# Replicas for tiles 4 to 7 issued earlier, and all head products of tiles 1 to 6 on GpSimd, in a two-layer conditioned transformer

**Profiler page.** One profiled execution on the slowest core, in us unless ns is written; L12 is line 12 of the kernel. 1 busy time (PEld: TensorE's weight loads), 2 busy tenths in 40 slices (PEclk: granted clock), 3 DMA queues, 4 the chain that ended last, 5 costly groups with the idle time before them and its releaser, 6 DMA issues.

```text
span 180.0 us, 5484 instructions
## 1 busy us (share of the span) xinstructions
PE 159.1 (88%) x2200; PEld 121.7 (68%) x2205; DVE 142.5 (79%) x409; ACT 99.6 (55%) x207; POOL 103.4 (57%) x176
## 2 busy tenths in 40 slices
PE   7999989539995999999999979998979889996993
PEld 2566648426794678878889748866848756874772
DVE  7655391087484999999998999999999999999611
ACT  3174758117668577688767784935835326451210
POOL 8310150021364484799699789699699598581100
PEclk9999999955899999999999999999999999999999
DMA  5981555999995000000000000000000000000010
GB/s 140 240 278 28 125 148 150 249 313 227 230 226 114 0 4 4 2 4 0 4 18 4 0 4 2 4 0 5 16 0 4 0 16 5 0 0 0 20 49 16
DMA packets 8284, 11.92 MB, mean 66 GB/s; under 512 B 1475, under 2 KB 6979, under 8 KB 8259
## 3 DMA queue, kind: packets, MB, share of 16 engines
q1 hardware_dynamic: 8004, 11.50, 25.7%
q10 hardware_dynamic: 254, 0.07, 0.2%
HBM read 10.76 MB, written 0.81 MB: 64 GB/s over the span
## 4 chain that ended last, share of the span: by engine, by line
PE 54%; DVE 22%; POOL 6%; issue 5%; ACT 5%; SPq 3%; DMA 3%; ACTq 0%; DVEq 0%
PE banks L1426 12%; PE banks L1357 6%; PE banks L1438 6%; DVE bank_d L849 4%; DVE s L826 3%; PE banks L1447 3%; POOL pq L275 3%; SPq L297 3%; PE banks L1459 3%; PE banks L1341 3%; POOL pa L283 3%; DMA MOD<-kept 3%; PE banks L1329 3%; PE banks L1410 2%; DVE pa L283 2%
## 5 line engine op out<-in xcount | busy, mean ns | idle before, releaser
L393 POOL TENSOR_TENSOR rstd<-ve,mhalf 128x1 f32<-128x1 f32 x32 | 18.5, 580 | 55.4 <-DVE ve L752 55.2
L275 POOL TENSOR_TENSOR pq<-QKV 128x288 f32<-128x288 f32 x56 | 43.0, 801 | 6.5 <-ACT QKV L578 6.5
L283 POOL TENSOR_TENSOR pa<-P,QKV 128x288 f32<-128x288 f32 x44 | 37.4, 880 | 3.6 <-ACT P L582 3.3
L1426 PE MATMUL banks<-xmT,w1m 128*128 128x128 f32 (+1 forms) x160 | 32.3, 284 | 1.2 <-ACT xmT L526 1.1
L1426 PE MATMUL banks<-xmT,rest 128*128 128x128 f32 (+1 forms) x160 | 30.9, 275 | 0.0
L1426 PEld LDWEIGHTS banks<-xmT,w1m 128*128 128x128 f32 (+1 forms) x160 | 22.6, 180 | 5.2 <-issue 1.6
L1438 PE MATMUL banks<-w,hT 128*128 128x144 f32 (+1 forms) x160 | 23.0, 292 | 1.0 <-ACT xmT L526 0.4
L1426 PEld LDWEIGHTS banks<-xmT,rest 128*128 128x128 f32 (+1 forms) x160 | 23.4, 181 | 0.0
L826 DVE TENSOR_REDUCE s<-pq 128x64 f32<-128x576 f32 x32 | 23.1, 732 | 0.3 <-POOL pq L275 0.3
L1438 PEld LDWEIGHTS banks<-w,hT 128*128 128x128 f32 (+1 forms) x160 | 20.5, 190 | 4.0 <-ACT hT L589 1.5
L849 DVE TENSOR_REDUCE bank_d<-pa 128x36 f32<-128x576 f32 x32 | 23.0, 739 | 0.0
(11 more groups left out here) (99 smaller groups left out, 324.4 us busy)
## 6 DMA issues: line engine op xcount, KB each, us to landing
MOD<-kept SPq DMA_DIRECT2D x16, 216.0 KB, 6.2
MOD<-kept SPq DMA_DIRECT2D x16, 108.0 KB, 4.0
wa<-in_wa SPq DMA_DIRECT2D x4, 270.0 KB, 5.4
MOD<-kept SPq DMA_DIRECT2D x20, 54.0 KB, 4.4
w<-in_dn SPq DMA_DIRECT2D x2, 360.0 KB, 6.3
w1m<-in_up SPq DMA_DIRECT2D x2, 288.0 KB, 5.8
out<-X SPq DMA_DIRECT2D x8, 72.0 KB, 1.6
X<-in_x SPq DMA_DIRECT2D x1, 432.0 KB, 7.0
```

The source lines that it names most:

```text
L275: return engine.tensor_tensor(pq[:, hs], q.unsqueeze(2).broadcast_to([P, n, H, HD]), k.unsqueeze(1).broadcast_to([P, n, H, HD]), ALU.mult)
L283: return engine.tensor_tensor(pa[:, hs], p.unsqueeze(2).broadcast_to([P, n, HD, H]), v.unsqueeze(1).broadcast_to([P, n, HD, H]), ALU.mult)
L393: nc.gpsimd.tensor_tensor(of(rstd[i], t)[:], of(ve[i], t)[:], mhalf[:], ALU.pow).then_inc(S[f"rstd{i}"], 1)
L1426: last = mm(dst, w1[i][k][:, m * P:m * P + cols], of(xmT[xi], t)[:, k, :], start=k == 0, stop=k == KC - 1)
```

**Starting point.**

- time, median of 3: 183.83 us (183.53 to 184.0)
- profiled execution: 182.08 us, its span 180.0 us
- busy PE, DVE, ACT, POOL: 159.1, 142.5, 99.6, 103.4 us
- DMA: 11.92 MB
- chain that ended last: PE 54%, DVE 22%, POOL 6%, issue 5%, ACT 5%, SPq 3%, DMA 3%

**Task.**

```python
# layer 0: causal attention over the 32 positions, 16 heads of 9
mod = silu(c) @ Wa + ba
sh_msa, sc_msa, g_msa, sh_mlp, sc_mlp, g_mlp = split(mod, 6, axis=1)
x = x + g_msa[:, None] * attn(modulate(ln(x), sh_msa, sc_msa))
x = x + g_mlp[:, None] * (silu(modulate(ln(x), sh_mlp, sc_mlp) @ W1 + b1) @ W2 + b2)

# layer 1: "attention" among the 16 heads of each position
ada = silu(c) @ ada_w + ada_b            # split in six as above
q, k, v = (modulate(layernorm(x), shift_msa, scale_msa) @ qkv_w + qkv_b).reshape(n, t, 3, 16, 9)
attn = softmax(einsum('nthd,ntkd->nthk', q * scale, k))
x = x + gate_msa * (einsum('nthk,ntkd->nthd', attn, v) @ proj_w + proj_b)   # heads transposed first
x = x + gate_mlp * (gelu(modulate(layernorm(x), shift_mlp, scale_mlp) @ fc1_w + fc1_b) @ fc2_w + fc2_b)
```

**Patch.**

- On SyncE's queue, `replicate(sp, 0, 4, TILES)` goes from behind `keep(sp, 1)` and the replicas of stages 1 and 2 to right behind `replicate(sp, 0, 2, 4)`.
- The first value piece of each tile from 1 to 6 (`value_products(t, 0)`) goes from VectorE to GpSimd. Tile 0 keeps two score and two value pieces on VectorE, tile 7 too.
- The memset of `rest1` goes from VectorE to GpSimd.
- `rstd1`, `rstd2` and `rstd3` have two buffers instead of one.
- The program order on all four compute engines and the banks in `HOME` are drawn anew; the work itself is the same. The calls of `keep_at_work` hold 23 matmuls instead of 25.

Cut to its core:

```diff
-    "V": (6, 1, 1, 2, 0, 2, 5, 3),
...
+    "V": (5, 0, 5, 4, 5, 0, 3, 0),
...
@@ -328,6 +328,7 @@
             sp.dma_start(w2[0][:].rearrange("p m n -> p (m n)"), src["dn0"]).then_inc(load["dn0"], 16)
             keep(sp, 0)
             replicate(sp, 0, 2, 4)
+            replicate(sp, 0, 4, TILES)
             replicate(sp, 1, 1, 2)
             sp.dma_start(wqkvm[:], src["qkv1"]).then_inc(load["qkv1"], 16)
             sp.wait_ge(S["zeros1"], 1)
@@ -335,7 +336,6 @@
             keep(sp, 1)
             replicate(sp, 1, 2, 4)
             replicate(sp, 2, 0, 1)
-            replicate(sp, 0, 4, TILES)
             sp.dma_start(wp1[:].rearrange("p j n -> p (j n)"), src["wp1"]).then_inc(load["wp1"], 16)
             replicate(sp, 2, 1, 2)
             sp.dma_start(w1m[1][:], src["up1"]).then_inc(load["up1"], 16)
@@ -376,6 +376,7 @@
 
             def rest_of_setup():
 
+                nc.gpsimd.memset(rest1[:], 0.0).then_inc(S["zeros1"], 1)
                 for ap in (ctx1, y1):
...
@@ -408,87 +409,93 @@
             rest_of_setup()
             inverse_root(1, 0)
             inverse_root(2, 0)
-            inverse_root(0, 1)
             pool.wait_ge(S["rstd0"], 3)
             inverse_root(3, 0)
+            inverse_root(0, 1)
             pool.wait_ge(S["rstd0"], 4)
             inverse_root(4, 0)
             pool.wait_ge(S["rstd0"], 5)
             inverse_root(5, 0)
-            pool.wait_ge(S["rstd0"], 6)
-            inverse_root(6, 0)
             inverse_root(0, 2)
             inverse_root(1, 1)
+            inverse_root(6, 0)
+            pool.wait_ge(S["rstd0"], 7)
+            inverse_root(7, 0)
+            score_products(0, 0)
             score_products(0, 1)
-            score_products(0, 0)
-            inverse_root(7, 0)
             inverse_root(1, 2)
             value_products(0, 2)
             inverse_root(2, 1)
             value_products(0, 3)
+            score_products(1, 3)
             score_products(1, 2)
-            score_products(1, 3)
             score_products(1, 1)
             score_products(1, 0)
+            value_products(1, 2)
             inverse_root(2, 2)
             inverse_root(3, 1)
             value_products(1, 3)
-            value_products(1, 2)
             value_products(1, 1)
+            value_products(1, 0)
             inverse_root(0, 3)
+            score_products(2, 1)
...
@@ -873,10 +881,9 @@
             statistics(1, 0)
             variance(1, 0)
             variance_eps(1, 0)
-            clear_values(1)
-            nc.vector.memset(rest1[:], 0.0).then_inc(S["zeros1"], 1)
             centre(1, 0)
             modulate(1, 0)
+            clear_values(1)
             causal_max(0)
             causal_shift(0)
             statistics(2, 0)
@@ -885,233 +892,228 @@
             variance(2, 0)
             dve.wait_ge(S["stats0"], 4)
             statistics(4, 0)
-            dve.wait_ge(S["var0"], 3)
+            dve.wait_ge(S["stats0"], 5)
+            statistics(5, 0)
             variance(3, 0)
-            dve.wait_ge(S["var0"], 4)
+            variance_eps(2, 0)
+            causal_sum_inverse(0)
+            causal_context(0)
+            statistics(6, 0)
             variance(4, 0)
-            statistics(5, 0)
-            dve.wait_ge(S["stats0"], 6)
-            statistics(6, 0)
-            causal_sum_inverse(0)
+            variance_eps(3, 0)
+            centre(2, 0)
+            dve.wait_ge(S["stats0"], 7)
+            statistics(7, 0)
+            dve.wait_ge(S["cen0"], 3)
+            centre(3, 0)
             variance(5, 0)
-            causal_context(0)
-            statistics(7, 0)
-            variance_eps(2, 0)
-            dve.wait_ge(S["ve0"], 3)
-            variance_eps(3, 0)
-            dve.wait_ge(S["ve0"], 4)
-            variance_eps(4, 0)
             gate(0, 0)
+            dve.wait_ge(S["var0"], 6)
             variance(6, 0)
             residual(0, 0)
+            variance_eps(4, 0)
             statistics(0, 1)
+            dve.wait_ge(S["ve0"], 5)
+            variance_eps(5, 0)
             variance(0, 1)
             variance_eps(0, 1)
-            variance_eps(5, 0)
-            centre(2, 0)
             centre(0, 1)
+            modulate(2, 0)
             modulate(0, 1)
-            modulate(2, 0)
-            variance(7, 0)
             causal_max(1)
             causal_shift(1)
-            centre(3, 0)
-            modulate(3, 0)
             centre(4, 0)
-            variance_eps(6, 0)
-            dve.wait_ge(S["ve0"], 7)
-            variance_eps(7, 0)
-            centre(5, 0)
-            modulate(4, 0)
-            dve.wait_ge(S["xm0"], 5)
-            modulate(5, 0)
-            centre(6, 0)
             gate(0, 1)
             causal_sum_inverse(1)
             residual(0, 1)
+            variance_eps(6, 0)
+            centre(5, 0)
             causal_context(1)
             statistics(0, 2)
+            modulate(3, 0)
             variance(0, 2)
+            centre(0, 2)
             variance_eps(0, 2)
-            centre(0, 2)
+            variance(7, 0)
+            modulate(4, 0)
             modulate(0, 2)
-            modulate(6, 0)
-            centre(7, 0)
             gate(1, 0)
             residual(1, 0)
             statistics(1, 1)
             variance(1, 1)
+            variance_eps(7, 0)
             variance_eps(1, 1)
             centre(1, 1)
             causal_max(2)
             modulate(1, 1)
             causal_shift(2)
+            centre(6, 0)
+            modulate(5, 0)
+            dve.wait_ge(S["xm0"], 6)
+            modulate(6, 0)
             score_products(0, 2)
             score_products(0, 3)
+            sum_scores(0, 0)
+            causal_sum_inverse(2)
+            sum_scores(0, 3)
+            causal_context(2)
+            sum_scores(0, 1)
...
@@ -1462,41 +1461,43 @@
 
             direct(1)
             transpose_norm(0, 0)
-            keep_at_work(psum[0], 2)
+            keep_at_work(psum[1], 2)
             values(0)
             queries_keys(0)
             modulation(0)
+            keep_at_work(psum[0], 1)
+            causal_scores(0)
             transpose_norm(1, 0)
-            causal_scores(0)
-            queries_keys(1)
-            keep_at_work(psum[2], 2)
+            pe.wait_ge(S["act_mod0"], 1)
+            direct_second()
             transpose_probs(0)
             values(1)
             weigh_values(0)
-            direct_second()
+            queries_keys(1)
+            pe.wait_ge(S["act_v"], 2)
             transpose_context(0)
-            keep_at_work(psum[0], 2)
+            keep_at_work(psum[1], 2)
             project0(0)
             modulation(1)
+            pe.wait_ge(S["dve_x0"], 1)
             causal_scores(1)
+            pe.wait_ge(S["act_mod1"], 1)
             transpose_norm(0, 1)
             transpose_norm(2, 0)
             hidden(0, 0)
-            pe.wait_ge(S["dve_s"], 2)
+            transpose_probs(1)
             values(2)
-            transpose_probs(1)
             mlp_out(0, 0)
             weigh_values(1)
             queries_keys(2)
+            pe.wait_ge(S["act_v"], 3)
             transpose_context(1)
-            pe.wait_ge(S["act_v"], 3)
             transpose_norm(3, 0)
             project0(1)
             pe.wait_ge(S["pe_xT0"], 4)
             transpose_norm(4, 0)
             transpose_norm(0, 2)
             causal_scores(2)
-            pe.wait_ge(S["dve_x0"], 2)
             qkv1(0)
             transpose_norm(1, 1)
             pe.wait_ge(S["dve_s"], 3)
...
```

More of the change, by code:

```diff
@@ L626, in _ @@
             copy_context(2)
+            exp_heads(0)
             copy_queries(3)
-            exp_heads(0)
             spread_values(4)
+            copy_norm(1, 2)
+            spread_keys(4)
             copy_norm(5, 0)
-            copy_norm(1, 2)
+            act.wait_ge(S["act_q"], 4)
             copy_queries(4)
-            spread_keys(4)
             copy_qkv(1)
@@ L637, in _ @@
             copy_probs(3)
+            silu_hidden(2)
             exp_causal(4)
-            silu_hidden(2)
+            spread_keys(5)
             copy_probs(4)
@@ L948, in _ @@
             causal_shift(2)
+            centre(6, 0)
+            modulate(5, 0)
+            dve.wait_ge(S["xm0"], 6)
+            modulate(6, 0)
             score_products(0, 2)
             score_products(0, 3)
-            sum_scores(0, 2)
[L952 to L957, removed]
+            sum_scores(0, 0)
[3 more added lines that the diff above has]
+            sum_scores(0, 1)
+            sum_scores(0, 2)
+            heads_max(0, 2)
             gate(1, 1)
@@ L962, in _ @@
             heads_shift(0)
+            centre(1, 2)
+            gate(2, 0)
             variance_eps(1, 2)
-            gate(2, 0)
-            centre(1, 2)
             residual(2, 0)
+            heads_sum(0)
+            statistics(2, 1)
+            heads_sum_inverse(0)
             modulate(1, 2)
-            statistics(2, 1)
+            variance(2, 1)
```

(346 more changed lines are left out.)

142 lines of the change are left out of this document (71 added, 71 removed), and 28 rows, old and new, of the table HOME.

**Outcome.** New time over old: 0.9616, so faster.

The kernel after takes 177.17 us (median), the kernel before 183.92 us beside it: 6.8 us less, ratio 0.9616 with a 95% interval of 0.9564 to 0.9668. The profiled execution took 176.81 us, its span is 175.0 us; that of the kernel before took 182.08 us with a span of 180.0 us, so the two profiles show 5.0 us of the 6.8 us.

What follows compares the result with a forecast made beforehand. It took VectorE's early wait for MOD rows, then full TensorE and VectorE, to bound the kernel. 183.8 - 8 (early wait, stand and clock) - 1 (products) + 1 (new waits) gives about 175.8 us, range 171.5 to 181.5.

Steps and rivals of the forecast that it cites:

- The early wait: Early at a `centre`: most of VectorE's 8.6 us wait for MOD rows goes, and TensorE's 5.1 us stand with it.
- The clock's term: TensorE between 36 and 46 us, granted clock 0.51: half of 7.04 us of matmuls, 3.5 us, comes back.
- The stand's term: Early, TensorE's stand of 5.1 us for the context from `causal_context(1)`, expected to go with VectorE's wait.
- the sum of 8: Early part: stand and clock gains together about 8 us, a little lost to what early replicas push back on the queue.
- The products' term: 72 to 165 us: six value products, 5.8 us, leave VectorE for GpSimd, which has room; no more than 1 us won.
- GpSimd's own cost: Value products moved to GpSimd: twelve halves at 0.880 us each, 10.6 us added there.
- new waits: Waits feared on GpSimd after the products move there, counted as 1 us lost.
- its way to the other side: After 100 us GpSimd's products turn the gain into waits, TensorE stays longer at low clock: 185.5 us; slower 0.10.

**Why the prediction was right, and which term was wrong.**

**The early wait was the gain, as forecast.** The prediction read that VectorE stood 8.6 us at a `centre` for MOD rows and TensorE 5.1 us behind it, then 10 us at half the clock, and counted 8 us for ending this by issuing the replicas of tiles 4 to 7 earlier. With nothing but the one `replicate` of tiles 4 to 7 moved up in the kernel before, the time went from 182.5 to 174.3 us, 8.2 us (the profiled span from 180.0 to 170.9 us, 9.1 us), and with it put back in the kernel after it went up to 186.4 us. That is the main cause of the measured gain: the kernel after stands 0.5 us at that wait.

**Why the lead lasts.** Behind the wait the kernel is full, TensorE first and then VectorE. A milestone shows it: `heads_max`, which VectorE runs once a tile. The steps between it from tile 1 to tile 7 sum to 85.3 us with early replicas and to 85.4 us without: 9.0 us won at tile 1 are 9.1 us at the last tile and at the end of the span.

**The clock's term was oversized.** 3.5 us was worked out as half of all matmul time at the lower level. With TensorE's stand filled by 22 matmuls on constant data, all else as before, the stretch from the context transposes behind the stand to the end of `qkv1(0)`, the q, k and v matmuls of tile 0 in layer 1, took 5.1 us instead of 7.9, so 2.8 us, of which 1.9 us was left at the last tile; the kernel took 180.7 us against 182.7. The 1.9 us are no clean measure, as the clock of that run fell again from 62 to 66 us. The stand's term was undersized instead: with the replicas early the transposes came 5.6 us earlier, not 5.1, and the sum of 8 held, 8.4 us at the end of `qkv1(0)`. The Trainium skill, "TensorE: Matmul & The Clock Gate", Part 1 on the clock gate, says that the lower rate is the default and that recent activity releases the upper one, 1.2 and 2.4 GHz. The runs agree: 0.51 of full speed behind a stand of 5.1 us, and 1.00 when that stand was filled.

**The products' term was wrong.** The prediction set 5.8 us off VectorE against 10.6 us onto GpSimd, saw that GpSimd had 15.7 us of idle time, and called it 1 us won and 1 us lost. Measured with every other instruction in the order of before, this part alone took the kernel from 182.5 to 188.4 us (ratio 1.0322; the profiled span from 180.0 to 184.2 us), and beside the early replicas from 0.9554 to 0.9839 of before (span from 170.9 to 177.2 us). The failed step is to compare busy sums. For each tile there is a ring: score products on GpSimd, sum, max and shift on VectorE, exp on ScalarE, value products on GpSimd, and then the next tile's score products. With the products alone moved in the order of before, the chain that ended last is this ring from 101 to 132 us, with 6.2 us of value products, 5.8 us of score products and 2.2 us of handover in one tile. In the kernel after it is the ring too (start us, us, what; pa are value products, pq score products):

```profile
109.30 4.61 POOL pa L283 x6
113.91 0.51 POOL rstd L394
114.41 1.58 POOL pa L283 x2
116.00 5.80 POOL pq L275 x8
...
121.82 0.76 DVE s L834
...
124.01 1.54 POOL pa L283 x2
```

From 109.30 to 121.80 us GpSimd works without a gap, and VectorE and ScalarE only hand over. Its idle time lies in that handover, about 2 us a tile, and can't be filled by products of the tile that is handed over. A piece is two instructions of GpSimd, here called halves: two more halves per tile lengthen the ring by their 1.6 us; the step from tile to tile grew by 0.7 to 1 us. That the difference is slack, as VectorE had been the limit before, is an inference. In the order of before the sums and the norms of other tiles then wait too: with the replicas early, moving the products raised VectorE's waits for GpSimd from 1.3 to 9.3 us.

**GpSimd's own cost was oversized.** The 0.880 us per half was the mean of a group of which some ran beside VectorE's products. Twelve halves more raised GpSimd's time on the value products by 8.4 us (37.4 to 45.8), and by 6.7 us in the order of before (37.8 to 44.5), not by 10.6 us. VectorE's time on them fell by 5.4 us (9.5 to 4.1), near the 5.8 us that were counted, but its whole busy time only by 1.0 us (142.5 to 141.5).

**What the forecast left out.** The new orders were counted as nothing. With both moves in the order of before the span was 177.2 us and the last `heads_max` at 153.8 us; with the new orders 175.0 and 151.5 us. They give back about 2 us. It need not be the engines' waits that they shorten: with both moves in the order of before TensorE's clock fell twice, to 0.50 at 98 and 129 us, with matmuls of the last chain in it, worth an estimated 2.4 us (2.9 us instead of 1.7 us for the four `qkv1` matmuls, twice), and in the kernel after it never fell. With the products alone moved in the order of before the clock stayed up from 47 us on, and there `heads_max` takes 89.9 us from tile 1 to tile 7, with the new orders 89.5 us. Which part of the new orders does it was not isolated: the orders of four engines, the banks, the memset of `rest1` on GpSimd and the second `rstd` buffers were changed together. With the products back on VectorE in the new order the kernel took 180.1 us (0.9891 of before) against 0.9616, so the new orders suit the products where they now are, better than the one other placement that was tried.

**The sum.** In profiled spans: 180.0 - 9.1 (replicas) + 6.3 (products, old order) - 2.2 (new orders) = 175.0 us, 5.0 us less than before. The medians differ by 6.8 us, as the profiled execution of the kernel before, 182.1 us, lay 1.8 us under its median. The forecast of 175.8 us for the time was near 177.2 us because its largest term was right, and in part by luck: the replicas brought 1 us more than the 8 us counted, and the products, counted as 1 us won and 1 us lost to new waits, cost 6.3 - 2.2 = 4.1 us together with the new orders. The 185.5 us of its way to the other side had no sum behind it; of what it feared, longer time at the lower clock did not come in the kernel after (1.00 throughout), and waits of VectorE for GpSimd did (1.3 to 4.8 us).

**What to carry to other kernels.**

A transfer that an in-order engine reaches early should be issued ahead of transfers that are needed later, and the price of not doing so was here the wait and, where TensorE stood for it, the matmuls at the lower clock behind it. Before moving work to an engine with idle time, look at what ends that idle time: if it is the handover of a ring in which this engine holds most of the time, added work can go into the step of the ring, whatever the busy share says (here 0.7 to 1.0 us of 1.6 us a tile). The order decides with it: in the kernel after, the same products taken back to VectorE cost 3.2 us at the last tile. Time each part of a compound change alone: here one moved line was worth 8 us (9.1 us in the profiled spans), more than the 6.8 us (5.0 us) of the whole, and the best kernel of the study is the one before with that line moved, 174.3 us.

**What the runs showed of the hardware.**

Value products of VectorE and GpSimd take longer where they overlap. Groups of the value products, line 283, by engine (count, then shortest, median and longest in ns), of the kernel before with only the replicas of tiles 4 to 7 issued earlier, between 120.7 and 126 us, and then of the whole kernel:

```profile
L283 POOL TENSOR_TENSOR pa<-P,QKV x5: 788/790/1307, 120.7 to 124.8; 128x288 f32<-128x288 f32 x5
L283 DVE TENSOR_TENSOR pa<-P,QKV x1: 1311/1311/1311, 124.2 to 124.2; 128x576 f32<-128x576 f32 x1
...
L283 DVE TENSOR_TENSOR pa<-P,QKV x10: 742/1114/1343, 48.7 to 150.3; 128x576 f32<-128x576 f32 x10
```

And of the kernel before with early replicas and the first value piece of tiles 1 to 6 on GpSimd, in a stretch where VectorE has no product:

```profile
L283 POOL TENSOR_TENSOR pa<-P,QKV x48: 779/792/889, 65.6 to 146.6; 128x288 f32<-128x288 f32 x48
```

A half, one of GpSimd's two instructions for a piece, takes 0.79 us as a rule. Beside a product of VectorE one took 1.31 us; with no product on VectorE none of 48 took over 0.89 us. VectorE's piece takes from 0.74 to 1.34 us. The Trainium skill, "GPSIMD Engine Reference", Specifications, says that GpSimd's SBUF interfaces are shared with VectorE and contended by VectorE instructions with two SBUF inputs, which these products are. The durations agree with it; no run here separated it from other causes. The mean of a group beside such work was too high a price for more of the same work once VectorE had given it up.
